# Counting edges with joint one-hots, and the ten first norms moved between the counting windows, in a two-layer graph network kernel

### Which function is being tuned?

```python
def _sparse_attention(x, src, dst, ...):          # per block
    q, k, v = ...                                 # (N, 4, 128) each, q scaled
    scores = jnp.einsum('ehd,ehd->eh', q[src], k[dst])
    ex = jnp.exp(scores - jax.ops.segment_max(scores, src)[src])
    attn = ex / jax.ops.segment_sum(ex, src)[src]
    return jax.ops.segment_sum(attn[:, :, None] * v[dst], src).reshape(N, D) @ wo + bo
cond = jax.nn.silu(emb @ f_w1 + f_b1) @ f_w2 + f_b2     # emb: sines and cosines of noise levels
for i in range(4):
    y = (x - mean) * rsqrt(var + 1e-5) * (1 + cond @ s1_w[i] + s1_b[i]) + cond @ b1_w[i] + b1_b[i]
    x = x + _sparse_attention(y, ...)
    x = x + mlp(second conditioned norm of x)
x = layernorm(x0 + x)
msg = einsum('ni,rio->rno', x, einsum('rb,bio->rio', w_comp, bases))[etype, src] * norm
x = layernorm(x + segment_sum(msg, dst) + h_bias)
```

### What was edited?

The one-hots change their roles. One, 128 x 125, marks the row of `src` within its tile of 125 (`OA`; slots 0 and 1 of four made by ScalarE, 2 and 3 by VectorE in one instruction); the other, 128 x 1250, marks tile of `src` and row of `dst` jointly, by a key computed once for all edges. Three matmuls of 500, 500 and 250 columns take the place of ten of 125. The counts start at -0.5, one VectorE instruction in place of two writes the window. The ten norms take their tiles of x one by one and stand between the counting windows in every engine's order. VectorE makes the table of windows before the embedding; the rest of the conditioning (`ez`, `hh`, `ct`) stands behind windows 0 and 1. The split `wsp` goes from GpSimd to ScalarE and VectorE, its loads from SyncE's queue to ScalarE's. The first two rows of the stack are copied on chip, and the table's writes go among the loads of x.

```diff
@@ SyncE: order of transfers
-            sp.wait_ge(s["wsp_ready"], 1)
-            sp.dma_start(xs, x_r).then_inc(s["x_in"], 16)
-            for t in range(NT):
-                sp.dma_start(x_dram[...], A["x"][...])
-            for g, b in enumerate(WEIGHT_PART):
-                for i in range(NB + 1):
-                    ...
-                    sp.dma_start(stack_dram[...], wsp[...]).then_inc(s["wstack_out"], 16)
-            sp.wait_ge(s["wstack_out"], 16 * len(WEIGHT_PART) * (NB + 1))
-            sp.dma_start(stack[0:KK, 4:6, :], stack_dram[:, 0:2, :]).then_inc(s["wo_in"], 16)
+            sp.wait_ge(s["wsp_ready"], 1)
+            for g, b in enumerate(WEIGHT_PART):
+                sp.dma_start(stack[g * KS:(g + 1) * KS, 4:6, :]..., wsp[0:KS, b, 0:2 * D]).then_inc(s["stack0_in"], 16)
+            sp.wait_ge(s["cond_h"], 1)
+            for t in range(3):
+                sp.dma_start(xt[:, t], x_r[:, t, :]).then_inc(s["xt_in%d" % t], 16)
             sp.wait_ge(s["csp_ready"], 1)
             ...
             head_weights(0, 0, 0)
+            for t in range(NT):
+                sp.dma_start(x_dram[...], A["x"][...])
+            writes = [(g, b, i) for g, b in enumerate(WEIGHT_PART) for i in range(NB + 1)]
+            for t in range(3, NT):
+                sp.wait_ge(s["y_ready"], t - 2)
+                sp.dma_start(xt[:, t % 3], x_r[:, t, :]).then_inc(s["xt_in%d" % (t % 3)], 16)
+                for g, b, i in writes[6 * (t - 3):6 * (t - 2)]:
+                    ...
+                    sp.dma_start(stack_dram[...], wsp[...]).then_inc(s["wstack_out"], 16)
@@ GpSimd
-            pool.wait_ge(s["wf_in"], 16 * NB * 10)
-            for a in range(3):
-                ch(pool.tensor_copy(wsp[:, a], wf))
-                if a < 2:
-                    ch(pool.tensor_tensor(wf, wf, wsp[:, a], ALU.subtract))
-            pool.sem_inc(s["wsp_ready"], 1)
             pool.wait_ge(s["ct_ready"], 1)
             for a in range(3):
                 ch(pool.tensor_copy(csp[:, a], ct if a == 0 else cr))
                 ...
             with pool.Fori(0, CH // CG) as m:
                 ...
@@ ScalarE
+            act.wait_ge(s["wf_in"], 16 * NB * 10)
+            for a in range(3):
+                if a:
+                    act.wait_ge(s["wsp_sub"], a)
+                act.activation(wsp[:, a], wf, ACT.Copy).then_inc(s["wsp_cast"], 1)
+            def src_onehots(w):
+                ...
+                with act.Fori(0, nu) as k_:
+                    act.wait_ge(s["a_ready"], u0 + k_ + 1)
+                    for j in range(CA):
+                        act.activation(AD[:, j, 0:TR], iota16[:, 0:TR], ACT.Abs, bias=enegr[:, ds(c, 1)])
+                    ...
+                    act.wait_ge(s["oh_used"], CU * u0 + CU * k_ + CA)
+                    act.activation(OA[:, 0:CA, 0:TR], AD[:, 0:CA, 0:TR], ACT.Relu, bias=one, scale=-1.0
+                                   ).then_inc(s["a_ready"], 1)
+            def log_counts(w):
+                ...
+                act.activation(lnt[:, b], counts(w), ACT.Relu, bias=mhalf[0:TR])
+                act.activation(lnt[:, b], lnt[:, b], ACT.Ln, bias=one[0:TR])
+                act.activation(lnt[:, b], lnt[:, b], ACT.Copy, scale=1.0 / SCALE).then_inc(s["cnt_ln"], 1)
+            for w in range(CW):
+                src_onehots(w)
+                if w == 0:
+                    act.wait_ge(s["cond_h1"], 1)
+                    act.activation(ez, ps_t[0:CD, 0:N], ACT.Exp, bias=nb1, scale=-1.0).then_inc(s["cond_e"], 1)
+                    log_counts(0)
+                if w == 1:
+                    first_std(0)
+                if w >= 3:
+                    first_lnT(w - 3)
+                if w >= 2:
+                    log_counts(w - 1)
+                    first_std(w - 1)
@@ TensorE
-                            for t in range(NT):
-                                last = mm(bank(3 * b2, 3)[0:TR, t * P:t * P + TR], OS[:, j, t * TR:(t + 1) * TR],
-                                          OD[:, j, 0:TR], False, False)
+            for w in range(CW):
+                ...
+                if w == 1:
+                    pe.wait_ge(s["cond_h"], 1)
+                    for c0, cn in CHUNKS:
+                        last = mm(ps_t[0:CD, c0:c0 + cn], fw2, hh[:, c0:c0 + cn])
+                    last.then_inc(s["cond_c"], 1)
+                if w >= 3:
+                    first_transposed(w - 3)
+                ...
+                        for b in range(3):
+                            tn = min(4, NT - 4 * b)
+                            last = mm(bank(b0 + b)[0:TR]..., OA[:, j, 0:TR], OS[:, j, 4 * b * TR:(4 * b + tn) * TR]..., False, False)
+                ...
+                if w >= 2:
+                    first_cond(w - 2)
+            for n in range(CW - 3, NT):
+                first_transposed(n)
+                if n + 1 < NT:
+                    first_cond(n + 1)
+                    ...
+                    kq_piece(0, n - CW + 3)
@@ VectorE
+            windows_table()
+            split_further("wsp_cast", "wsp_sub", 0, wf, wf, wsp[:, 0])
+            split_further("wsp_cast", "wsp_sub", 1, wf, wf, wsp[:, 1])
             dve.wait_ge(s["cond_in"], 80)
             ch(dve.tensor_copy(fr, fri))
             ...
             def onehots(w):
                 ...
-                        dve.tensor_scalar(OS[:, j, :], iota16[:, 0:N], ed[:, 0, ds(c, 1)], None, ALU.is_equal)
-                        dve.tensor_scalar(OD[:, j, 0:TR], iota16[:, ds(w * TR, TR)], ed[:, 1, ds(c, 1)], None,
+                        if j == CA:
+                            dve.wait_ge(s["oh_used"], CU * u0 + CU * k_ + CU)
+                            dve.tensor_tensor(OA[:, CA:CU, 0:TR], iota16..., erow_of..., ALU.is_equal)
+                        dve.wait_ge(s["oh_used"], CU * u0 + CU * k_ + j + 1)
+                        dve.tensor_scalar(OS[:, j, :], iota16[:, 0:N], ekey[:, ds(c, 1)], -WSTEP * w, ALU.subtract,
                                           ALU.is_equal).then_inc(s["oh_ready"], 1)
+            def bias(w):
+                dve.wait_ge(s["cnt_ln"], w + 1)
+                dve.scalar_tensor_tensor(Lb[:, :, w * TR:(w + 1) * TR], counts(w), BIG, lnt[:, w % 2],
+                                         ALU.mult, ALU.min).then_inc(s["dve_cnt"], 1)
+            for w in range(CW):
+                onehots(w)
+                if w == 0:
+                    dve.wait_ge(s["cond_e"], 1)
+                    ch(dve.tensor_scalar(ez, ez, 1.0, None, ALU.add))
+                    ch(dve.reciprocal(ez, ez))
+                    dve.scalar_tensor_tensor(hh, ps_t[0:CD, 0:N], fb1, ez, ALU.add, ALU.mult).then_inc(s["cond_h"], 1)
+                    bias(0)
+                if w == 1:
+                    dve.wait_ge(s["cond_c"], 1)
+                    dve.tensor_scalar(ct[0:CD], ps_t[0:CD, 0:N], fb2, None, ALU.add).then_inc(s["ct_ready"], 1)
+                    first_stats(0)
+                if w >= 2:
+                    if w >= 3:
+                        first_low(w - 3)
+                    first_norm(w - 2)
+                    bias(w - 1)
+                    first_stats(w - 1)
```

More of the change, by code:

```diff
@@ L22 @@
 NEG = -1.0e30
+BIG = 2.0 ** 101
+WSTEP = 2048.0
 PAD_DST = 2047
@@ L59, in graph_kernel @@
     HALF = CH // 2
-    CW, CU = NT, 4
+    CW, CU, CA = NT, 4, 2
     WD = P // BS
@@ L165, in graph_kernel @@
         eps = small[:, 0:1]
+        mhalf = small[:, 60:61]
+        ones_b = small[:, 62:63].bitcast(BF16)[:, 0:1]
+        nhalf_b = small[:, 63:64].bitcast(BF16)[:, 0:1]
         one, mone = small[:, 1:2], small[:, 2:3]
@@ L362, in _ @@
             load(fb2, A["L0_gnn_f_b2"].rearrange("(c o) -> c o", o=1), s["cond_in"])
[L364 to L371, removed]
             sp.wait_ge(s["chunk_mm"], 1)
@@ L502, in _ @@
             ch(pool.memset(eps, 1e-5))
+            ch(pool.memset(mhalf, -0.5))
+            ch(pool.memset(ones_b, 1.0))
+            ch(pool.memset(nhalf_b, -0.5 / P))
             ch(pool.memset(one, 1.0))
@@ L616, in _, with count_banks, counts @@
                 extra_gathers(T, first, xb + x1 - 1, x2, 1)
-        def counts(b):
-            return bank(3 * b, 3)[0:TR, 0:NT * P].rearrange("p (t c) -> p t c", c=P)[:, :, 0:TR]
+        def count_banks(w):
+            return 0 if w < 2 else 3 * ((w - 1) % 2)
+        def counts(w):
+            return bank(count_banks(w), 3)[0:TR, 0:NT * P].rearrange("p (t c) -> p t c", c=P)[:, :, 0:TR]
         def kq_pieces(n):
@@ L636, in _ @@
             act.sem_inc(s["proj_ev"], 1)
+            act.wait_ge(s["memset_done"], 2)
+            for i in range(NB):
+                for j, (w, b) in enumerate((("s1_w", "s1_b"), ("b1_w", "b1_b"), (None, "bo"), (None, "m_b2"),
+                                            ("s2_w", "s2_b"), ("b2_w", "b2_b"))):
+                    c = slice(j * D, (j + 1) * D)
+                    if w:
```

(237 more changed lines are left out.)

132 lines of the change are left out of this document (59 added, 73 removed).

### What does the profiler show before the change?

One profiled execution on the slowest core, in us unless ns is written; L12 is line 12 of the kernel. 1 busy time (PEld: TensorE's weight loads), 2 busy tenths in 40 slices (PEclk: granted clock), 3 DMA queues, 4 the chain that ended last, 5 costly groups with the idle time before them and its releaser, 6 DMA issues. The chain is left out here.

```text
span 2566.0 us, 38051 instructions
## 1 busy us (share of the span) xinstructions
PE 2330.8 (91%) x12852; PEld 1797.2 (70%) x12853; DVE 1187.7 (46%) x2524; ACT 737.1 (29%) x1025; POOL 504.3 (20%) x554
## 2 busy tenths in 40 slices
PE   1777499999999999999999999899999969999998
PEld 0667387887658888766888875688886546666664
DVE  7878832333553333455433346433334534445452
ACT  0121143444124444411544431244442120010000
POOL 5555662000000000000000000100000035444440
PEclk9998699999999999999999999999999989999999
DMA  1211010003000000300000030100015144444441
GB/s 24 87 28 33 2 16 13 8 4 112 13 29 14 13 12 0 112 17 26 14 12 12 19 93 21 30 5 12 12 50 169 43 131 137 120 117 130 116 127 41
DMA packets 84558, 126.73 MB, mean 49 GB/s; under 512 B 20233, under 2 KB 45867, under 8 KB 84249
## 3 DMA queue, kind: packets, MB, share of 16 engines
q1 hardware_dynamic: 63033, 71.78, 9.3%
q0 software_dynamic: 21376, 53.14, 7.9%
HBM read 109.10 MB, written 18.08 MB: 50 GB/s over the span
## 5 line engine op out<-in xcount | busy, mean ns | idle before, releaser
L777 PE MATMUL ps<-hbuf 128*125 128x125 bf16 (+2 forms) x5200 | 715.2, 293 | 71.5 <-DVE hbuf L1199 33.2
L777 PEld LDWEIGHTS ps<-hbuf 128*125 128x125 bf16 (+2 forms) x5200 | 633.9, 177 | 183.2 <-issue 83.6
L1306 DVE CUSTOM_DVE_ANT_0 hbuf<-ps,arena 125x1250 f32<-125x1250 f32 x160 | 233.5, 1460 | 372.7 <-PE ps L777 372.7
L680 ACT ACTIVATE hbuf<-hbuf,small 125x1250 f32<-125x1250 f32 x160 | 214.2, 1339 | 346.0 <-DVE small L1311 346.0
L315 POOL CAST w_hi<-hbuf 128x1024 fp32r<-128x1024 f32 (+1 forms) x30 | 24.7, 824 | 1351.1 <-PE ps L777 697.6
L590 POOL DMA_INDIRECT hbuf<-x_dram,idx x200 | 192.9, 965 | 216.7 <-PE ps L777 177.8
L777 PE MATMUL ps<-y_hi,w_hi 128*128 128x500 f32 (+1 forms) x576 | 212.7, 369 | 11.3 <-DVE y_lo L1253 6.1
L692 ACT ACTIVATE hbuf<-ps 125x1250 f32<-125x1250 f32 x160 | 194.6, 1216 | 47.9 <-PE ps L947 47.1
L777 PE MATMUL ps<-y_hi,w_lo 128*128 128x500 f32 (+1 forms) x576 | 204.8, 356 | 0.0
L777 PE MATMUL ps<-y_lo,w_hi 128*128 128x500 f32 (+1 forms) x576 | 204.8, 355 | 0.0
L947 PEld LDWEIGHTS ps<-ident,hbuf 125*125 125x125 f32 x1600 | 196.9, 188 | 6.7
(11 more groups left out here) (182 smaller groups left out, 2752.1 us busy)
## 6 DMA issues: line engine op xcount, KB each, us to landing
xs<-x_dram SPq DMA_DIRECT2D x4, 2500.0 KB
x_dram<-xs SPq DMA_DIRECT2D x40, 250.0 KB
w<-in_L_gnn_m_w SPq DMA_DIRECT2D x8, 1024.0 KB, 6.4
arena<-in_L_gnn_bases SPq DMA_DIRECT2D x8, 1024.0 KB, 13.6
hbuf<-in_L_gnn_wq SPq DMA_DIRECT2D x16, 256.0 KB
hbuf<-in_L_gnn_wk SPq DMA_DIRECT2D x16, 256.0 KB
hbuf<-in_L_gnn_wv SPq DMA_DIRECT2D x16, 256.0 KB
w<-in_L_gnn_wo SPq DMA_DIRECT2D x4, 1024.0 KB
```

Of the source, the lines that this page charges most:

```text
L680: act.activation(S[0:TR, t % 2], S[0:TR, t % 2], ACT.Exp, bias=nmx[:, t:t + 1], scale=SCALE, accum_out=den[:, t:t + 1]).then_inc(s["exped" ...
L777: return pe.matmul(o_, l_, r_, start=start, stop=stop)
L1306: dve.tensor_tensor_reduce(out=S[0:TR, t % 2], in0=ps_s[0:TR, 0:N], in1=Lb[:, t, :], scale=1.0, scalar=-3.0e38, op0=ALU.add, op1=ALU.max, ...
```

### What were the times without the change?

| what | value |
| --- | --- |
| time, median of 3 runs | 2568.01 us (2566.67 to 2572.06) |
| the profiled execution, its own time | 2567.84 us |
| its span in the trace | 2566.0 us |
| TensorE busy, of the span | 2330.8 us, 91% |
| VectorE / ScalarE / GpSimd busy | 1187.7 / 737.1 / 504.3 us |
| counting, first one-hot to end of the last bias | 70.57 to 273.58 us |
| ten first norms, first statistics to first projection | 277 to about 320 us |
| TensorE busy / VectorE busy, 70 to 270 us | 156.7 / 163.8 us, granted clock 0.90 |
| TensorE busy / VectorE busy, 277 to 320 us | 17.4 / 34.3 us, granted clock 0.50 |
| first head's scores and weighted sums begin | about 348 us |

### What was predicted before the run?

GpSimd, waiting for a later ct, was taken to set the end of the first 400 us; the second head starts 24 us later and everything behind moves: 2568 + 24 = 2592 us, range 2570 to 2612.

### What happened to the run time?

The edit cost 0.95% of the run time.

The changed kernel takes 2593.44 us, median of 4 runs (2591.26 to 2594.89), against 2568.53 us for the kernel before (2566.67 to 2572.06): ratio 1.0095, 95% interval 1.0077 to 1.0112. It is slower by 24.9 us. The profiled execution took 2592.76 us, its span is 2591.0 us.

The account below looks back on a forecast made before the run.

Parts of the forecast that it names:

- GpSimd already sets the end of the first part, up to the second head's projections, in the kernel before: Before the second head's projections: TensorE, done with the first head, already waits 4.67 us for GpSimd's weight split.
- `ct` is ready near 99 us, 30 us later than before: Conditioning behind two counting windows: counting starts near 50 us, window 1 ends at 97, ct near 99 instead of 69.35.
- The rounds take 310 us, and the second head starts near 424: GpSimd's 21 gather rounds: 310 us rather than 315, coefficients end near 420, second head's projections start 24 us later.
- The first head begins some 40 us earlier on TensorE: Counting windows: one-hots cost VectorE about 13 us each, most of 43 us of norms hides; gain becomes waiting for GpSimd.
- The way to the other side, `ct` by 90 us and all rounds at 13.1 us: GpSimd's rounds: coefficients would end near 376 us, time about 2549 us; chance of faster by over 0.2% was 0.11.

### Why was the prediction right about the end, and wrong about TensorE's gain?

The prediction was slower, 2592 us (2570 to 2612); measured were 2593.44 us. The main cause of the outcome is that the conditioning `ct` is ready later, because it now stands behind two counting windows, and that GpSimd can only then begin the 21 rounds of gathers that it makes before the split of the second head's weights. The second head's projections start 26.3 us later (426.15 against 399.82 us), and the rest takes the same time (2164.9 and 2166.2 us). With five of the rounds put into GpSimd's idle time ahead of `ct`, and nothing else touched, the changed kernel took 2555.76 us. With the conditioning put back ahead of the counting, it took 2580.23 us.

*GpSimd already sets the end of the first part, up to the second head's projections, in the kernel before.* Right. TensorE waited 4.67 us for the split there; with one gather round moved into GpSimd's idle time, the wait was gone and the kernel before took 2564.52 us, where the unchanged one took 2569.65 on that chip.

*`ct` is ready near 99 us, 30 us later than before.* It was 103.9 us, 34.6 later. The forecast let counting start near 50 us; it started at 57.4, since the split of the norm weights and the embedding hold VectorE until 53.9 us and the first window's entry takes 3.5 us more. The reciprocal of 7.95 us then stands between windows 0 and 1, as forecast. These are the rows of VectorE that make the 103.9, from the changed kernel's timeline:

```profile
57.42 1.00 DVE L1301 TENSOR_SCALAR hbuf<-iota,hbuf 128x1250 bf16<-128x1250 f16 x2 [3.51 <-issue]
...
74.05 7.95 DVE L1379 RECIPROCAL arena<-arena 16x1250 f32<-16x1250 f32 x1
82.04 1.51 DVE L1380 SCALAR_TENSOR_TENSOR arena<-ps,w,arena 16x1250 f32<-16x1250 f32 x1
83.47 1.44 DVE L1307 SCALAR_TENSOR_TENSOR arena<-ps,hbuf 125x1250 f32<-125x1250 f32 x1
...
102.39 1.50 DVE L1384 TENSOR_SCALAR arena<-ps,w 16x1250 f32<-16x1250 f32 x1
```

*The rounds take 310 us, and the second head starts near 424.* They took 308.0 us and it started at 426.15 us. That the sum came within 2 us owes something to chance: `ct` was 5 us later than forecast, and the split of `ct`, at 9.7 us, and the rounds were 3 us shorter together. The rounds are long while other transfers are under way and short behind them. In the changed kernel the copies of `csp`, the weights, the copies of x and the table's writes are issued from 113 to 233 us; a round ending at 178.57 us took 16.0 us and waited 4.18 us for its gathers, a round ending at 407.47 us took 13.1 and waited 1.54. With the conditioning put back ahead of the counting, two early rounds fell between the copies of x (issued until 110 us) and the first of the table's writes (from 145 us), and they waited only 1.60 and 1.56 us. The Trainium skill says (Trainium Kernel Development and Optimization, Key Constraints) that transfers issued from different engines' queues run on the same 16 DMA engines and interleave; the trace agrees in so far as the wait was 4.18 us beside the writes and 1.54 us without them. A gather's own row, 0.94 us, is not its transfer: the eighth gather's row of that round ended at 405.92 us, and the product that needs it began at 407.47 us, 1.54 us later. The Trainium skill says (Perfetto Trace Analysis, DMA Instruction — SWDGE (GPSIMD)) that the row ends when the descriptors are made, not when the data has moved; the trace agrees, by these 1.54 us.

*The first head begins some 40 us earlier on TensorE.* This step failed. With a gather round moved early in the kernel before, and five in the changed one, so that neither waits for GpSimd, the change gains 8.8 us (2564.52 less 2555.76 us), and in the traces it finished the first head at 386.4 instead of 395.15 us, which are the ends of these two rows of TensorE, of the kernel before and of the changed one:

```profile
393.90 1.25 PE L947 MATMUL ps<-ident,hbuf 125*125 125x125 f32 x10
```

```profile
385.17 1.25 PE L1032 MATMUL ps<-ident,hbuf 125*125 125x125 f32 x10
```

The forecast took a window's one-hots to need only about 13 us of VectorE, and most of the norms to hide between the windows. Neither came. The one-hots of a window took 13.5 to 14.9 us in the last eight windows of the kernel before and 14.6 to 15.4 us in the last seven of the changed one. Here is VectorE in the kernel before:

```profile
142.81 0.53 DVE L1198 TENSOR_SCALAR hbuf<-iota,ed 128x1250 bf16<-128x1250 f16 x1
143.26 0.24 DVE L1199 TENSOR_SCALAR hbuf<-iota,ed 128x125 bf16 x1
143.42 0.53 DVE L1198 TENSOR_SCALAR hbuf<-iota,ed 128x1250 bf16<-128x1250 f16 x1
```

and in the changed one:

```profile
143.11 2.03 DVE L1301 TENSOR_SCALAR hbuf<-iota,hbuf 128x1250 bf16<-128x1250 f16 x4
145.28 0.42 DVE L1296 TENSOR_TENSOR hbuf<-iota,hbuf 128x250 bf16<-128x250 f16 x1
145.61 2.04 DVE L1301 TENSOR_SCALAR hbuf<-iota,hbuf 128x1250 bf16<-128x1250 f16 x4
```

Before, the small one-hot's row overlaps with the wide ones on both sides of it, so that a chunk took 0.61 us in all (142.81 to 143.42). Now four chunks take 2.50 us (143.11 to 145.61), 0.62 each. And the norms stand in the windows' chain. Here is the seam of two windows in the changed kernel, from the timeline of VectorE, ScalarE and TensorE:

```profile
228.04 14.89 PE L842 MATMUL ps<-hbuf 128*125 128x500 bf16 x60 [3.49 <-ACT hbuf L677]
...
239.90 1.29 ACT L685 ACTIVATE hbuf<-ps,small 125x1250 f32<-125x1250 f32 x1
...
241.22 1.28 ACT L687 ACT_TABLE_LOAD   x1
...
242.77 0.81 PE L842 MATMUL ps<-zeros,small 128*125 128x512 bf16 x3
...
243.88 1.25 ACT L689 ACTIVATE hbuf<-hbuf 125x1250 f32<-125x1250 f32 x1
244.12 0.69 DVE L1329 SCALAR_TENSOR_TENSOR arena<-ps,arena 125x512 f32<-125x512 f32 x1 [0.84 <-PE ps L842]
...
245.15 1.28 ACT L699 ACT_TABLE_LOAD   x1
245.45 1.45 DVE L1307 SCALAR_TENSOR_TENSOR arena<-ps,hbuf 125x1250 f32<-125x1250 f32 x1
...
247.65 0.18 DVE L1316 BATCH_NORM_AGGREGATE small<-small 125x2 f32<-125x6 f32 x1
247.87 0.29 ACT L699 ACTIVATE small<-small 125x1 f32<-125x1 f32 x1 [1.44 <-DVE small L1316]
249.95 0.40 ACT L673 ACTIVATE hbuf<-iota,hbuf 128x125 f16<-128x125 f16 x1 [1.79 <-issue]
...
250.62 1.00 DVE L1301 TENSOR_SCALAR hbuf<-iota,hbuf 128x1250 bf16<-128x1250 f16 x2 [2.79 <-issue]
...
251.65 14.85 PE L842 MATMUL ps<-hbuf 128*125 128x500 bf16 x60 [3.08 <-DVE hbuf L1301]
```

TensorE's counting products of one window end at 242.9 us and those of the next begin at 251.65: 8.7 us without counting. In between VectorE ends one norm, writes the bias and takes the next tile's statistics, ScalarE goes through the log, loads a table for it and another behind it, and waits for those statistics before it can make its one-hots, and these two pay 2.8 and 1.8 us to enter the next window. Behind a seam TensorE is slow at first: its granted clock was 0.63 from 227 to 235 us and 1.00 from 235 to 243 us. From the first product at 228.04 to that at 251.65 us a window takes 23.6 us, where the kernel before counted ten windows and their biases in 203.0 us, 20.3 each. In all, the ten windows, now with eight norms between them, take 244.3 us (57.42 to 301.72, the end of the last bias), 41.3 more than before; from there to the end of the first head, where two norms still stand, it is 84.7 us instead of 121.6, 36.9 less. About 10 of the 41.3 are the reciprocal with its neighbours between windows 0 and 1: with the conditioning put back ahead of the counting, the time from the first one-hot to the end of the first head was 318.5 us instead of 329.0. The kernel before took 324.6, 4.4 us less than the changed one; so what TensorE gains is the counting's start, 13.2 us earlier, less those 4.4. The seams are read from the traces; no run took the norms out of them. The failed step did not move the forecast time, since TensorE's arrival, at 386.4 us, was early in either case.

*The way to the other side, `ct` by 90 us and all rounds at 13.1 us.* Neither came: `ct` at 103.9 us, rounds at 14.7 on average. Nor was the 2549 us that it gave to be had by this: with five rounds moved ahead of the wait for `ct`, so that GpSimd no longer held TensorE up, the changed kernel took 2555.76 us.

### What carries over to other kernels?

Before a stage is made faster, follow every engine's own order of work to its next appointment with the path that sets the end: here GpSimd had 322 us of work (103.96 to 426.10 us) between `ct` and a split that TensorE would need, so the time of `ct` was worth more than all that was saved on TensorE and VectorE. Work that nobody needs soon (the coefficients are used at the end) must not stand, in one engine's order, between an early input and a result that is needed next. And norms moved between the windows hide only if each engine has time to spare at the seam; look at the seam's chain, not at the engines' busy shares. A group's busy sum is not time to be saved where its rows overlap with another's: look at the pace from start to start.

### What did the runs show of the hardware?

After the 39.7 us wait TensorE began at the lower of its two clocks. The timeline of TensorE in the changed kernel, four matmuls of 500 columns behind the wait:

```profile
426.73 0.62 PE L842 MATMUL ps<-y_lo,w_hi 128*128 128x500 f32 x1
427.15 0.62 PE L842 MATMUL ps<-y_hi,w_lo 128*128 128x500 f32 x1
...
431.11 0.39 PE L842 MATMUL ps<-y_hi,w_hi 128*128 128x500 f32 x1
431.34 0.39 PE L842 MATMUL ps<-y_lo,w_hi 128*128 128x500 f32 x1
```

The first ten or so start 0.42 us apart, 1.2 GHz for 500 columns, and then 0.23; the granted clock is 0.50 from 426.1 to 430.4 us and 1.00 from 430.9 to 436 us. With five gather rounds moved ahead of the wait for `ct`, and so no wait, they start 0.23 us apart from the second on. By these rows the wait costs about 2 us more than its length (10 x 0.19 us), but the time from the second head's start to the end does not show it: 2164.9 us with the wait and 2165.1 without. The 4.67 us wait in the kernel before ended the same way, 0.42 us apart, so this makes no difference between the two.

VectorE was slow while GpSimd split `ct` (103.96 to 113.3 us in the changed kernel): two wide one-hots took 2.37 us at 107.20, where two took 1.00 us at 134.21, and the one-hot of 128 x 250 took 2.76 us at 109.49, where it took 0.42 us at 135.13. In the kernel before, the small one-hot took 2.54 us at 71.03, beside the same split.
